# Two layers interleaved on one core: the order of their work within a step on VectorE and ScalarE

**Trace summary.** The page is one execution under the profiler, slowest core; times in us unless marked ns, Lnnn a source line. Parts: engine busy times, 40 slices in busy tenths (PEclk is TensorE's granted clock), DMA queues, the critical chain, the costliest instruction groups (busy, mean ns, idle before and its releaser), DMA issues. The chain is left out here.

```text
span 4688.3 us, 92884 instructions
## 1 busy us (share of the span) xinstructions
PE 3858.5 (82%) x35913; PEld 2592.0 (55%) x35913; DVE 2542.9 (54%) x5727; ACT 2196.9 (47%) x4976; POOL 1248.8 (27%) x1743
## 2 busy tenths in 40 slices
PE   4888889788888878889788897888978788898876
PEld 2555556465555555555555564655656555555545
DVE  4555465555645555465555655556555564655544
ACT  2545355454544535455354554545545354554532
POOL 2232322313222132322323222132221322223210
PEclk9989889899898988989898898888989889998986
DMA  2000000000000000000000000000000000000000
GB/s 60 1 6 2 8 2 1 8 2 8 2 5 5 2 8 2 8 2 1 8 2 8 2 1 8 2 8 2 1 9 2 8 2 6 4 1 6 2 3 3
DMA packets 32352, 25.46 MB, mean 5 GB/s; under 512 B 4368, under 2 KB 30544, under 8 KB 31856
## 3 DMA queue, kind: packets, MB, share of 16 engines
q1 hardware_dynamic: 31856, 18.72, 1.4%
HBM read 14.52 MB, written 4.19 MB: 4 GB/s over the span
## 5 line engine op out<-in xcount | busy, mean ns | idle before, releaser
L538 ACT ACTIVATE ATT<-PS,NMX 128x512 f32<-128x512 f32 x1024 | 694.9, 683 | 764.9 <-DVE NMX L758 763.3
L758 DVE TENSOR_REDUCE NMX<-PS 128x1 f32<-128x512 f32 x1024 | 656.5, 683 | 418.7 <-PE PS L987 417.8
L987 PE MATMUL PS<-QKT 64*128 64x512 f32 x2048 | 660.4, 728 | 155.2 <-issue 113.8
L994 PEld LDWEIGHTS PS<-ID,ATT 128*128 128x128 f32 x4096 | 481.7, 150 | 436.4 <-issue 411.4
L1035 PE MATMUL PS<-ATT,VE 128*64 128x128 f32 x8192 | 613.0, 297 | 4.0 <-ACT ATT L559 4.0
L994 PE MATMUL PS<-ID,ATT 128*128 128x128 f32 x4096 | 609.7, 296 | 0.3
L1035 PEld LDWEIGHTS PS<-ATT,VE 128*64 128x64 f32 x8192 | 490.9, 149 | 79.0 <-issue 45.3
L622 ACT ACTIVATE WATT<-WATT 128x512 f32<-128x512 f32 x256 | 161.6, 631 | 665.2 <-DVE WATT L863 422.7
L481 POOL COPY RECB<-REC 128x512 f32<-128x512 f32 x128 | 78.6, 614 | 1418.7 <-DVE REC L763 1418.7
L559 ACT ACTIVATE ATT<-PS 128x512 f32<-128x512 f32 x800 | 444.7, 602 | 0.0
L779 DVE TENSOR_REDUCE SS<-SQ 128x5 f32<-128x320 f32 x256 | 124.5, 486 | 428.9 <-ACT VE L551 260.5
(11 more groups left out here) (194 smaller groups left out, 6436.1 us busy)
## 6 DMA issues: line engine op xcount, KB each, us to landing
X<-in_x SPq DMA_DIRECT2D x32, 256.0 KB, 2.8
out<-X1B SPq DMA_DIRECT2D x16, 256.0 KB, 2.2
WQKV<-in_wqkv SPq DMA_DIRECT2D x1, 768.0 KB, 4.7
WG<-in_wg_t SPq DMA_DIRECT2D x1, 576.0 KB, 5.4
WU<-in_wu_t SPq DMA_DIRECT2D x1, 576.0 KB, 6.4
WD<-in_wd_t SPq DMA_DIRECT2D x1, 576.0 KB, 7.7
WO<-in_wo_t SPq DMA_DIRECT2D x1, 512.0 KB, 5.3
W<-in_w SPq DMA_DIRECT2D x2, 256.0 KB, 4.0
```

Of the source, the lines that this page charges most:

```text
L538: act.activation(PR[:, u % NP, :], PS[:, plan.bank("scores", u), :], ACT.Exp, bias=NMX[:, u:u + 1], accum_out=SUM[:, u:u + 1]).then_inc(s. ...
L758: dv.tensor_reduce(NMX[:, u:u + 1], PS[:, plan.bank("scores", u), :], AX.X, ALU.max, negate=True).then_inc(s.neg_max, 1)
L987: pe.matmul(PS[:, banks[half], :], QKT[rows, g % 2, j % 2, t * P:(t + 1) * P], QKT[rows, g % 2, 2, :], start=True, stop=True).then_inc(s.s ...
L994: last = pe.transpose(PS[:, bank, k * P:(k + 1) * P], PR[:, v % NP, k * P:(k + 1) * P], ID[:, :])
```

**Starting point.**

| what | value |
|---|---|
| time, median of 3 runs | 4690.24 us (4687.67 to 4693.96) |
| profiled execution: its time, its span | 4690.14 us, 4688.3 us |
| TensorE, VectorE, ScalarE, GpSimd busy | 82%, 54%, 47%, 27% |
| first-layer maximum (VectorE, L758), 1024 times | mean 683 ns, 656.5 us |
| first-layer exponential (ScalarE, L538), 1024 times | mean 683 ns, 694.9 us |
| second-layer maximum (VectorE, L860), 192 times | mean 690 ns, 132.5 us |
| second-layer subtraction (VectorE, L863), 256 times | median 692 ns |
| second-layer exponential (ScalarE, L622), 256 times | mean 631 ns, 161.6 us |

**Computes.**

```python
x = L0_attn_inputs                                # (16, 512, 128)
xn = _layernorm(x)
s = _L0_attn_ref(xn, ...)       # 16 heads of 64, 4 key heads, RMS norm and rotary on q and k, full softmax
g = _silu(_L0_ffn_ref(xn, ...)) # 16 experts, 4 chosen of 2 groups, and a shared one
x = x + s * g
xn = _layernorm(x)
s = _L1_attn_ref(xn, ...)       # 16 heads of 8, windows of 64 that overlap and are blended, then an MLP with GELU
g = _silu(_L1_ffn_ref(xn, ...)) # gated MLP on values rounded to FP4 in blocks of 16
return x + s * g
```

**Patch.**

`both` gets a third argument. With it, the first piece of the second layer comes behind the first half of the first layer's step, right ahead of the second piece, instead of in front of it. VectorE and ScalarE set it; TensorE and GpSimd keep the old order, and steps from the 33rd on are as before.

```diff
-        def both(layer0, layer1):
+        def both(layer0, layer1, ahead=False):
             n = 0
             while layer0 is not None or layer1 is not None:
-                if n < STEPS and layer1 is not None and next(layer1, OVER) == OVER:
+                if not ahead and n < STEPS and layer1 is not None and next(layer1, OVER) == OVER:
                     layer1 = None
                 if layer0 is not None:
                     said = next(layer0, OVER)
                     if said == OVER:
                         layer0 = None
+                if ahead and n < STEPS and layer1 is not None and next(layer1, OVER) == OVER:
+                    layer1 = None
                 if layer1 is not None and n < STEPS and next(layer1, OVER) == OVER:
                     layer1 = None
...
# on ScalarE and on VectorE
-                    both(layer0() if b0 is not None or nxt is not None else None, layer1() if b1_ is not None else None)
+                    both(layer0() if b0 is not None or nxt is not None else None, layer1() if b1_ is not None else None, True)
```

**Forecast.** TensorE was taken to bound the kernel, 82% busy, its named idle time mostly waits for ScalarE's first-layer exponentials. At most 200 us gained, with 30 us of stalls against it, gave 170 us net: 4520 us, between 4440 and 4630.

**Effect.** The kernel now needs 3.8% more time.

The changed kernel took 4871.4 us (4858.53 to 4879.97, 4 runs) against 4692.1 us (4687.67 to 4696.66, 4 runs) for the kernel before: ratio 1.038, 95% interval 1.0354 to 1.0405. It is slower by about 180 us. The profiled execution of it spans 4878.2 us.

What follows compares the result with a forecast made beforehand.

Steps and rivals of the forecast that it cites:

- A wait for first-layer exponentials bounds TensorE, and moving the maxima ahead shortens it: Transposes and projections wait 397.7 us for first-layer exponentials; earlier maxima bring these up to 1.8 us sooner, shortening waits equally.
- Nothing is added or removed, only moved: Whole change: the work stays the same and only its order changes; no size was given for this.
- The late subtraction of the windows makes the next scores wait, 2 us a pass: Second layer's scores wait for the previous step's later subtraction; short steps stall TensorE, 2 us a pass, 30 us in all.
- The strongest way to a slower kernel: Late subtraction stalls TensorE in nearly all 16 second-layer steps, 240 us, against half the gain: about 4830 us; slower 0.08.
- The window gain of at most 13 us a pass: First-layer exponential waits, about 25.7 us in each two-layer pass, could shrink by at most 13 us, 200 us in all.

**Why the prediction was wrong.**

The main cause: the second layer's pieces outside its windows come too late. In the steps with the output projection, the normalisation and the MLP, TensorE issues a piece of the second layer at the start of a step and the next piece, which needs ScalarE's or VectorE's answer to it, in the middle of the same step or at the start of the next. In the old order those engines gave that answer first, while TensorE made the first layer's scores. In the new order it comes after the step's maxima and exponentials, which themselves wait for the scores. TensorE works in order, so it stands still with everything behind it. With the new order in these steps alone (from the 26th of 32 on) the kernel took 5006.93 us, 7.0% more than before. In the whole change these seven steps lost 20.2 us a pass, 303 us in the 15 passes with both layers, and the first six steps 4.8 us, 72 us; the steps between, with the pairs of window blocks, gained 14.0 us, 210 us.

- *A wait for first-layer exponentials bounds TensorE, and moving the maxima ahead shortens it: right.* These waits fell from 397.7 to 186.0 us, by 212 us, where at most 200 had been forecast; 21 us of that came back as a wait of the same transposes for GpSimd's reciprocal sums, which rose from 4.2 to 25.4 us. With the new order in the window steps alone (the 7th to 25th) the kernel took 4473.01 us, 4.5% less than before.
- *"Nothing is added or removed, only moved": this step failed.* The sum had one term against the gain, and it concerned the windows. It did not ask what the moved pieces are in the other 13 steps: there they are links of a chain whose answers TensorE needs within a step, and this cost stood in the sum at nothing. TensorE's wait for the normalised tokens rose from 29.2 to 74.5 us, for the key evacuations from 2.6 to 63.9, for the GELUs from 0.8 to 72.6, for the FP4 layer's product from 9.5 to 44.6. Before, TensorE was busy in 32.3 of the 35.3 us of the last seven steps, so 2.9 us a pass was all that they had to gain; that stood in the trace. After, it idled 16.6 us there in the pass looked at, and its matmuls took 38.1 us.
- *Something was added, too.* The GELUs had been neighbours across the border between two steps; the new order put exponentials between them, with two more table loads a pass. Taking the four GELUs together again, and changing nothing else, gave 4757.37 us instead of 4871.4. The loads are the smaller part: two more of them a pass in the kernel before, with nothing else moved, made 4713.72 us instead of 4684.69. ScalarE's table load is 1.28 us in the trace, and the next starts at once behind the activation between.
- *The late subtraction of the windows makes the next scores wait, 2 us a pass: right for the scores, but not the whole.* Before, TensorE waited 7.3 + 2.8 + 3.8 = 13.9 us for the subtraction and the masking behind it, in the whole kernel; after, 58.7 + 22.2 + 33.0 = 113.9 us, so 100 / 15 = 6.7 us a pass more. The scores' share went from 3.8 to 33.0 us, 1.9 us a pass, as forecast. The other 4.7 us were overlooked: the products of an earlier pair wait for the subtraction of the same step too. The strongest way to a slower kernel had been put there; it was the wrong place, since the window steps gained in spite of it.
- *The window gain of at most 13 us a pass: right in size, for part of the reason.* It was 14.0 us. In one pass 12.9 us went from the window steps, and only 4.6 us of it was idle time, since 6.8 us of waits for the subtraction and the masking and 1.4 us for GpSimd came in where 12.7 us of waits for exponentials went. The other 8.3 us is the same matmuls at a higher granted clock, 0.96 instead of 0.89; the estimate had no such term.

On the table loads the Trainium skill, "ScalarE: Activation LUTs", section "What ACT_TABLE_LOAD costs", gives about 1283 ns for the load and about 1380 ns of drain, 2.66 us for a switch. The trace agrees on the load, 1.28 us, and shows no drain: in the kernel with the two added loads, the second GELU ends at 2179.48 us (2178.21 + 1.27) and the third starts at 2182.29, and two loads and a 0.20 us activation fit into those 2.8 us. The measurement decides; by the page the two loads in the 16 passes with GELUs would be 2 x 2.66 x 16 = 85 us of ScalarE's time, an estimate, where ScalarE's busy time rose by 43.6 us (2196.9 to 2240.5) with the small activations, and the kernel's time by some 33 us.

Not tried alone: the first six steps, whose 4.8 us a pass are read from the trace and agree with what the other two parts leave over; and whether VectorE's or ScalarE's share of the new order counts for more.

**What to carry to other kernels.**

When a loop interleaves two chains by a rule of position, a change of the rule moves every piece, not only those that one has looked at: list the pieces step by step, and ask of each who waits for its answer, and where that engine stands by then. A stretch in which the bounding engine hardly waits has little to gain by a new order (here at most 2.9 of 35.3 us) and may have much to lose (20.2 us), so restrict the order to the steps with the waits; here the restricted form was 4.5% faster where the general one was 3.8% slower. Look across the borders too: activations of one table may be neighbours only because one step ends with what the next begins with.

**What the runs showed of the hardware.**

Waiting was paid twice. In the last seven of the 32 steps of a pass, TensorE was granted 1.00 of its clock (2.4 GHz) throughout before the change. After it, TensorE stood still there for 3.8, 2.1 and 4.8 us in the pass looked at, and the granted clock fell: it was 0.50 (1.2 GHz) behind the longest of these waits, while the first half of the MLP's second product ran, and those 16 matmuls took 3.78 us instead of 1.95. The reverse in the windows: the exponentials' waits there, up to 2.6 us long before, were 0.7 us at most after, waits of up to 2.0 us for the subtraction came in, and TensorE's idle time fell from 21.0 to 16.4 us; the granted clock rose from 0.89 to 0.96, or from 0.91 to 0.99 in another pass. That the waits move the clock is read from the order in time; no run changed the clock alone.

Over the whole kernel the form with the new order in the windows alone has 3701.8 us of TensorE busy against 3858.5 us before, for the same 35913 matmuls, at a mean granted clock of 0.936 instead of 0.899; the form with it from step 25 on has 3963.4 us at 0.881. So of the 219 us by which the first one's span is shorter (4688.3 to 4469.1 us), 157 are matmul time and not idle time. The mean clock of a span does not give the matmul time by itself: the kernel after, with the new order everywhere, has 3884.1 us of TensorE busy at 0.904, more than the kernel before at 0.899. Why is not shown.
